# Patch embedding copied by column and kept off memory for the first two batches, weight loads ahead of the store, twenty early expert blocks

## The diff under test

- The image is copied into patch order in halves of one patch column (ScalarE the first half, VectorE the second), three column buffers in turn, two columns ahead of the transposes, instead of the whole image at once after the attention weights. The attention weights are staged in another place and prepared behind the column loop. TensorE runs 24 small products before the loop.
- Batches 0 and 1 get their first rows (class token, patches, text) by transfers straight into hA; the patches by one transfer for each column and batch. All batches' embeddings go to the token rows in memory in 16 transfers, without the scratch tensor in between.
- Within a step the fast weights, and those slow weights whose staging buffer was freed in an earlier step, are loaded before the store of the step instead of behind it.
- 20 early blocks instead of 16. The table for them is made in the step before the last, and the first tile's loads, staging and transposes lie in the last step; the work between the early blocks is moved by about one block.

```diff
-        SOON_PAIR, SOON = 5, 16
+        WARM_START = 24
+        SOON_PAIR, SOON = 5, 20
...
-        wqk_in = stage_s[:, 0:3 * 256].rearrange("p (g c) -> p g c", g=3)
...
+        wqk_in = scratch[:, S_WIN:S_WIN + 3 * 256].rearrange("p (g c) -> p g c", g=3)
...
+        XROWS = 3 * PS // 2
+
+        def patch_half(w, h):
+
+            src = xp3.rearrange("p (i w j) -> p i w j", w=GRID, j=PS)[:, h * XROWS:(h + 1) * XROWS, w, :]
+            return xq3[:, w % 3, h * XROWS * PS:(h + 1) * XROWS * PS].rearrange("p (i j) -> p i j", j=PS), src
...
-            sp.dma_start(hd3[:, 0, :], cls[0].to_broadcast([B, C])).then_inc(s_hd, 16)
-            sp.dma_start(hd3[:, 1 + NPATCH:T, :], txt).then_inc(s_hd, 16)
...
+            for b in range(2):
+                sp.dma_start(hA[b][0:1, 0, :], cls[0]).then_inc(hA_new[b], 16)
+                sp.dma_start(hA[b][1 + NPATCH:HT, 0, :], txt[b, 0:HT - 1 - NPATCH, :]).then_inc(hA_new[b], 16)
+                sp.dma_start(hA[b][0:HT, 1, :], txt[b, HT - 1 - NPATCH:TXT, :]).then_inc(hA_new[b], 16)
...
+            sp.dma_start(hd3[:, 0, :], cls[0].to_broadcast([B, C])).then_inc(s_hd, 16)
+            for w in range(GRID):
+                sp.wait_ge(emb_ok, w + 1)
+                for b in range(2):
+                    sp.dma_start(hA[b][1 + w:2 + w + (GRID - 1) * GRID:GRID, 0, :],
+                                 emb[GRID * b:GRID * b + GRID, w, :]).then_inc(hA_new[b], 16)
+                if w == 1:
+                    sp.dma_start(hd3[:, 1 + NPATCH:T, :], txt).then_inc(s_hd, 16)
+
+            for b in range(B):
+                sp.dma_start(hd3[b, 1:1 + NPATCH, :].rearrange("(h w) c -> h (w c)", h=GRID),
+                             emb[GRID * b:GRID * b + GRID].rearrange("p w c -> p (w c)")).then_inc(s_hd, 16)
             load_slow(0, slice(0, 2), slow_up_in)
             load_slow(0, slice(2, 3), slow_down_in)
-
-            sp.wait_ge(emb_ok, GRID)
-            hdp = hd3[:, 1:1 + NPATCH, :].rearrange("b (h w) c -> b h w c", h=GRID)
-            sp.dma_start(emb_dram, emb).then_inc(s_emb_st, 16)
-            sp.wait_ge(s_emb_st, 16)
-            sp.dma_start(hd3[:, 1:1 + NPATCH, :], emb_dram.rearrange("(b h) w c -> b (h w) c", h=GRID)).then_inc(s_hd, 16)
-            sp.wait_ge(s_hd, 64)
...
+            def fill_rows():
+
+                sp.dma_start(slots_dram[E * CAP:SPARE, :].rearrange("(k p) c -> p k c", p=128),
+                             empty[:].unsqueeze(1).to_broadcast([128, 8, ROW])).then_inc(s_dummy, 16)
+                sp.dma_start(out[N:N + 128, :], empty[:, 0:C]).then_inc(s_dummy, 16)
...
-                if b >= 2:
-                    sp.wait_ge(xn_ok, n(b, 2))
+                if b == 2:
+                    sp.wait_ge(s_hd, 16 * (B + 3))
+                sp.wait_ge(xn_ok, n(b, 2))
                 load_rows(hA[b % 2], b, hA_in[b % 2])
...
+            def load_weights(s, ahead):
+
+                e = SLOW_UP_AT.get(s)
+                if on(e) and ahead == (UP_AT_OF[e - 1] < s):
+                    sp.wait_ge(up_prep, e)
+                    load_slow(e, slice(0, 2), slow_up_in)
+                e = SLOW_DOWN_AT.get(s)
+                if on(e) and ahead == (DOWN_AT_OF[e - 1] < s):
+                    sp.wait_ge(down_prep, e)
+                    load_slow(e, slice(2, 3), slow_down_in)
+                e = FAST_AT.get(s)
+                if on(e) and ahead:
+                    if e == 1:
+                        sp.wait_ge(a_pre, PRE_STAGE)
+                        sp.wait_ge(t_pre, PRE_T)
+                        sp.wait_ge(v_pre, PRE_V)
+                        sp.wait_ge(g_pre, PRE_G)
+                    else:
+                        sp.wait_ge(hebb_down_in[(e - 2) % 2], 16 * turns(e - 2, 2))
+                        sp.wait_ge(hebb_up_in[(e - 2) % 2], 32 * turns(e - 2, 2))
+                    load_fast(e)
+
             def step(s):
                 a2, f, g, r1 = (batch(s, o) for o in (-2, 0, 1, 3))
-                if on(a2):
+                if on(a2) and a2 >= 2:
                     load_hA(a2)
                 if on(r1):
                     load_hR(r1)
@@ -475,53 +517,30 @@
                     else:
                         sp.wait_ge(s_zero, 16 * NBUF)
                     spread_heads(f)
+                if s == 1:
+                    fill_rows()
                 if on(g):
                     sp.wait_ge(mT_ok, n(g))
                     settle(sp)
                     for h in range(2):
                         sp.dma_start(qpack[g % NBUF][96 + h:97 + h].rearrange("h p (a t) -> h (p a) t", a=2).bitcast(F32),
                                      mT[NH * h:NH * h + NH, :].bitcast(F32)).then_inc(m_in[g % NBUF], 16)
+                load_weights(s, True)
+                if s == LAST:
+                    sp.wait_ge(tab_ok, 1)
+                    sp.wait_ge(sc_done, 128 * SOON_PAIR)
+                    for r in range(4):
+                        load_tile(r, r, False)
                 if on(r1):
                     store_out(r1)
-                if s == 0:
-                    sp.wait_ge(a_pre, PRE_STAGE)
-                    sp.wait_ge(t_pre, PRE_T)
-                    sp.wait_ge(v_pre, PRE_V)
-                    sp.wait_ge(g_pre, PRE_G)
-                e = SLOW_UP_AT.get(s)
-                if on(e):
-                    sp.wait_ge(up_prep, e)
-                    load_slow(e, slice(0, 2), slow_up_in)
-                e = SLOW_DOWN_AT.get(s)
-                if on(e):
-                    sp.wait_ge(down_prep, e)
-                    load_slow(e, slice(2, 3), slow_down_in)
-                e = FAST_AT.get(s)
-                if on(e):
-                    if e > 1:
-                        sp.wait_ge(hebb_down_in[(e - 2) % 2], 16 * turns(e - 2, 2))
-                        sp.wait_ge(hebb_up_in[(e - 2) % 2], 32 * turns(e - 2, 2))
-                    load_fast(e)
+                load_weights(s, False)
 
...
+            keep_warm(WARM_START)
+
+            def transpose_patches(w):
+                banks = pS if w % 2 == 0 else (pQ, pR)
+                if w > 1:
+                    pe.wait_ge(patch_ta, w - 1)
+                    pe.wait_ge(patch_tv, w - 1)
+                pe.wait_ge(patch_xa, w + 1)
+                for k in range(KC):
+                    if k == KC // 2:
+                        pe.wait_ge(patch_xv, w + 1)
+                    last = tr(banks[k // 3][:, (k % 3) * NTOK:(k % 3 + 1) * NTOK], xq3[:, w % 3, k * 128:(k + 1) * 128],
+                              ident[0:NTOK, 0:NTOK])
+                last.then_inc(patch_tr, 1)
+
+            transpose_patches(0)
+            for w in range(GRID):
+                if w + 1 < GRID:
+                    transpose_patches(w + 1)
...
+                    if u == 10 and s == LAST:
+                        pe.wait_ge(tab_ok, 1)
+                        transpose_slots(0, 0, 0, False)
...
+            def split_patches(w):
+
+                dst, src = patch_half(w, 0)
+                sc.copy(dst, src).then_inc(patch_xa, 1)
+
+            act.wait_ge(s_x[0], 16)
+            act.wait_ge(s_x[1], 16)
+            split_patches(0)
+            split_patches(1)
             for w in range(GRID):
                 act.wait_ge(patch_tr, w + 1)
                 if w > 1:
                     act.wait_ge(patch_mm, w - 1)
                 bank = pS[0] if w % 2 == 0 else pQ
...
+                    split_patches(w + 2)
+                if w == 3:
+                    act.wait_ge(s_wq, 16 * 5)
+                    sc.copy(wqk_in[:, :, C:256], wqk_in[:, :, CA:C]).then_inc(a_pre, 1)
+                    sc.copy(wv_in[:, :, C:256], wv_in[:, :, CA:C]).then_inc(a_pre, 1)
+                    act.wait_ge(a_pre, 1)
+                    sc.mul(wqk_in[0:64], wqk_in[0:64], SCALE).then_inc(a_pre, 1)
...
+            def split_patches(w):
+
+                dst, src = patch_half(w, 1)
+                v.tensor_copy(dst, src).then_inc(patch_xv, 1)
+
+            dve.wait_ge(s_x[1], 16)
+            dve.wait_ge(s_x[2], 16)
+            split_patches(0)
+            split_patches(1)
...
-                    if s == LAST and u in (0, 3, 7):
-                        if u == 0:
-                            dve.wait_ge(cnt_cp, 1)
-                            dve.wait_ge(pv_ok[(UNITS - 1) % UR], un(B - 2, UNITS - 1))
-                        lists_soon((0, 3, 7).index(u))
+                    if s == LAST and u in (3, 4):
+                        if u == 3:
+                            dve.wait_ge(tab_ok, 1)
...
-                        dve.wait_ge(hA_in[p2 % 2], 32 * turns(p2, 2))
+                        if p2 < 2:
+                            dve.wait_ge(hA_new[p2], 16 * (3 + GRID))
+                        else:
+                            dve.wait_ge(hA_in[p2 % 2], 32 * (p2 // 2))
...
+                    if s == LAST - 1 and u >= 9:
+                        if u == 9:
+                            dve.wait_ge(cnt_cp, 1)
```

(173 more changed lines are left out.)

250 lines of the change are left out of this document (77 added, 173 removed).

## What the kernel has to compute

```python
# x (16,3,112,112), txt (16,128,192); P = 16, so 7 x 7 patches of 3*16*16 = 768 values each
patches = _patchify(x)                                   # (16, 49, 768)
emb = jnp.einsum('blk,ke->ble', patches, W) + b          # (16, 49, 192)
h = jnp.concatenate([cls, emb, txt], axis=1)             # (16, 178, 192)
h = h + attention(layernorm(h))                          # 12 heads of 16
h = h + moe(layernorm(h))                                # 8 experts, hidden 768, top 2 of 8
# moe: W1 = w_fast1 + m_gate1 * w_slow1 + h_fast1, W2 likewise; relu squared between them
```

## The kernel as it stood

| | |
|---|---|
| median of 3 runs | 731.2 us |
| profiled execution: its own time, its span | 723.4 us, 721.2 us |
| TensorE matmul busy | 604.4 us, 84% |
| VectorE, ScalarE, GpSimd busy | 412.9, 303.6, 281.9 us |
| mean granted TensorE clock | 0.854 |
| moved by DMA | 73.84 MB, mean 102 GB/s |
| issue of one short transfer on the SyncE queue (0.62 us and 0.61 us for the first two of the token rows) | about 0.6 us |
| the chain that ended last | PE 44%, DMA 22%, SyncE queue 15% |

### Its profile

The page is one execution under the profiler, slowest core; times in us unless marked ns, Lnnn a source line. Parts: engine busy times, 40 slices in busy tenths (PEclk is TensorE's granted clock), DMA queues, the critical chain, the costliest instruction groups (busy, mean ns, idle before and its releaser), DMA issues.

```text
span 721.2 us, 15078 instructions
## 1 busy us (share of the span) xinstructions
PE 604.4 (84%) x4444; PEld 503.3 (70%) x4445; DVE 412.9 (57%) x1195; ACT 303.6 (42%) x959; POOL 281.9 (39%) x390
## 2 busy tenths in 40 slices
PE   0750679997988999999897986988879999999991
PEld 0750576775766767766675755888869999999991
DVE  0342525565687676788765554647745555555551
ACT  1300214353564553565453333544425555544450
POOL 6021011243137273655535263265733333333332
PEclk9985565596899795899778588999999999999997
DMA  9582466766457475575726332133242222232221
GB/s 265 187 180 75 128 172 119 196 119 140 128 115 158 97 200 99 127 198 128 158 81 153 72 71 62 12 70 54 55 93 41 41 42 43 44 44 44 44 23 17
DMA packets 75666, 73.84 MB, mean 102 GB/s; under 512 B 16858, under 2 KB 64562, under 8 KB 75554
## 3 DMA queue, kind: packets, MB, share of 16 engines
q1 hardware_dynamic: 48696, 52.66, 27.4%
q0 software_dynamic: 25536, 19.66, 18.9%
q10 hardware_dynamic: 1376, 0.82, 0.6%
HBM read 45.42 MB, written 16.55 MB: 86 GB/s over the span
## 4 chain that ended last, share of the span: by engine, by line
PE 44%; DMA 22%; SPq 15%; issue 6%; DVE 6%; ACT 3%; POOL 2%; DVEq 1%; ACTq 0%; POOLq 0%
PE pQ L814 8%; DMA out_rows<-probs,gate_row 6%; PE pQ L688 5%; DMA hA<-h_tokens 4%; SPq L462 4%; PE pS L803 4%; PE pS L656 4%; PE pS L798 4%; PE pT L798 3%; DMA kdiag<-qk_lo 3%; SPq L411 3%; SPq L431 3%; PE pT L670 3%; PE pT L593 2%; PE pV L626 2%
## 5 line engine op out<-in xcount | busy, mean ns | idle before, releaser
L968 ACT ACTIVATE probs<-pT 89x356 f32<-89x356 f32 x192 | 88.7, 464 | 169.6 <-PE pT L670 166.4
L1739 POOL DMA_INDIRECT out_rows<-probs,gate_row x52 | 89.1, 1713 | 153.0 <-DVE probs L1508 68.8
L1399 DVE TENSOR_REDUCE mx<-pS 89x2 f32<-89x356 f32 x192 | 96.3, 521 | 54.6 <-PE pS L656 52.7
L814 PE MATMUL pQ<-experts,vboth 128*128 x624 | 112.4, 330 | 0.9 <-DVE vboth L1503 0.9
L814 PEld LDWEIGHTS pQ<-experts,vboth 128*128 128x128 f32 x624 | 101.8, 192 | 2.1 <-issue 1.5
L656 PE MATMUL pS<-kdiag,qpack 96*89 96x356 f32 x192 | 82.5, 434 | 23.9 <-DMA kdiag<-qk_lo 16.3
L1489 DVE TENSOR_TENSOR vboth<-stage_s 128x384 f32<-128x384 f32 x104 | 57.7, 558 | 64.5 <-ACT stage_s L1041 64.5
L670 PE MATMUL pT<-qpack,kdiag 98*89 98x178 f32 x384 | 75.9, 294 | 1.6 <-DMA qpack<-mT 1.1
L1623 POOL DMA_INDIRECT slots<-slot_rows,rowi x64 | 68.0, 1063 | 21.3 <-issue 20.4
L670 PEld LDWEIGHTS pT<-qpack,kdiag 98*89 98x89 f32 x384 | 67.4, 194 | 8.8 <-issue 3.4
L798 PE MATMUL pS<-vboth,up_w 128*128 128x128 f32 x312 | 63.9, 288 | 5.9 <-issue 2.8
(11 more groups left out here) (272 smaller groups left out, 1237.1 us busy)
## 6 DMA issues: line engine op xcount, KB each, us to landing
xs<-slots SPq DMA_DIRECT2D x52, 97.0 KB, 2.0
experts<-in_L_ffn_w_fast SPq DMA_DIRECT2D x8, 576.0 KB
stage_s<-in_L_ffn_w_slow SPq DMA_DIRECT2D x8, 576.0 KB, 5.8
experts<-in_L_ffn_h_fast POOLq DMA_DIRECT2D x8, 576.0 KB, 8.2
qpack<-qk_hi SPq DMA_DIRECT2D x32, 133.5 KB
kdiag<-qk_hi SPq DMA_DIRECT2D x64, 66.8 KB
experts<-in_L_ffn_w_fast SPq DMA_DIRECT2D x8, 384.0 KB
stage_s<-in_L_ffn_w_slow SPq DMA_DIRECT2D x8, 384.0 KB
```

Of the source, the lines that this page charges most:

```text
L814: last = mm(pQ[:, 0:C], hid[par][:, k * 128:(k + 1) * 128], experts[:, bass.ds(ew, 1), c0:c0 + C].rearrange("p a w -> p (a w)"), start=(k ...
L968: sc.activation(probs[:, u % UR].rearrange("p h t -> p (h t)"), pT[u % 2][0:HT, 0:2 * T], ACT.Exp).then_inc(ex_ok[u % UR], 1)
L1399: v.tensor_reduce(mx[:, :, pp, a], pS[u % 2][0:HT, 0:2 * T].rearrange("p (h t) -> p h t", h=2), AX.X, ALU.max).then_inc(mx_ok[u % UR], 1)
L1739: g.indirect_dma_start(out, bass.IndirectOffsetOnAxis(ap=gate_row[r][:, 1:2].bitcast(U32), axis=0), ygate[r % 2], None, compute_op=ALU.add ...
```

## Expected

Before the first step a serial chain, not any engine, was taken to bound the kernel. From 731 us, 18 for the start, 8 for the steps and 9 for the hand-over were subtracted: 696 us, range 682 to 714.

## Measured

New time over old: 0.950, so faster.

The changed kernel takes 696.5 us (median of 4, 688.7 to 703.8), the kernel before on the same chip 729.8 us (727.9 to 733.1): ratio 0.950, 95% interval 0.941 to 0.960. The profiled execution is the longest of the four, 703.8 us with a span of 701.9 us, against 723.4 and 721.2 us before, so the pair of traces shows 19.3 us of the 33 us.

What follows compares the result with a forecast made beforehand.

Steps and rivals of the forecast that it cites:

- the hand-over to the expert blocks: Last step and early blocks: first tile and staging moved, four more blocks cover late scatters and lists; 9 us gained.
- The start: Before the first step: first layer norm near 42 us, 23 us earlier, 5 us given back; net 18 us gained.
- the column loop: Prologue: not waiting for attention weights or whole image, it starts near 15 us, ends near 36; length stays 21 us.
- the 5 us of lead given back to the transfers: Prologue: expert 0's loads, which used to run in the gap, now meet the first steps, costing 5 us.
- its rival: SyncE queue falls behind, holds head spreads; start's 18 us gained, 1.5 us lost per step, 740 us; slower over 1%: 0.03.
- The order inside the step: Attention steps: weights issued before the store are some 3 us further along when rows are asked for; net 8 us gained.
- the loads of hA: In the steps: hA's load, issued behind the weights, takes 10.66 us; it was to gain 2 us each time.
- five such pieces: Chain of waits in the steps: the hA load shows about five times, 2 us each, 10 us before the deduction.

## Afterwards

### Why the prediction came out right, and which of its steps did not

The forecast was 696 us, and 696.5 was measured, against 729.8 for the kernel before beside it; but the total came out by errors of opposite sign in its three terms.

- **The main cause is the hand-over to the expert blocks.** It was forecast at 9 us, from TensorE's idle time around the second table and the first hand-over. Put alone into the kernel before, it gives 711.3 us against 726.4, 15.1 us of the 33; the ratio of the two, 0.9745, makes it 18.5 us (8 to 30). From the last attention step to the end the traces need 310.0 us before and 294.2 after, with 13 of the 16 us in TensorE's waits (21.3 us to 8.4); no other part has a stage of the traces that is as steady (310 to 314 us in three traces with the old hand-over, 293.9 to 294.6 in four with the new). Most of that hangs on the twenty early blocks: with 16 and everything else changed the stretch is 305.9 us, with one wait of 10.2 us for the tile that needs the second table, and the kernel takes 708.3 us against 728.9 for the kernel before (ratio 0.972, where the whole change has 0.950). The mechanism was right and the size was not: TensorE's idle 6 us near the second table and some 3 us at the first tile were counted (7.6 us of waits for tiles), while the waits for the last batches' transposes between the early blocks (3.5 us), for a projection in the last step (2.8 us) and for the second tile's staging (2.0 us) were not.
- **The start was forecast at 18 us net and is worth about 4.** Put alone into the kernel before, it gives 722.5 us against 726.4 (ratio 0.9952, 0.991 to 1.000). Two steps of the term failed. First, the column loop was to start near 15 us and end near 36 once it no longer waited for the attention weights. Its transposes start at 16.6 us, but the second half of the first column is copied only at 19.13 us, the patch weights land only at 22.65 us, and the first products run at a granted clock of 0.50 to 0.62 where it was 1.00 before; the last column comes at 43.3 instead of 45.5 us. Secondly, the 5 us of lead given back to the transfers were too few: the first norm does start at 48.5 instead of 65.5 us, as the round trip of 20 us became 5, but the first spread of the heads is issued at 71.7 instead of 75.8 us. SyncE stands in front of it, with 16 stores of embeddings, weights and a bias, and then waits 8.7 us for the fill of 8 spare rows that batch 2 needs, which lands together with the 768 KB of the bias (70.8 and 70.7 us). With the fill moved into the column loop and the bias behind the spread, the spread is issued at 61.2 us and TensorE's first scores start at 74.0 instead of 79.3 us; which of the two moves did it was not tried, and that the kernel's end moves is not shown (690.1 us, ratio 0.955 against 0.950). The forecast had named this queue in its rival; it took the lead, but did not slow the steps (317.8 us after, 317.3 before).
- The Trainium skill says on its page "DMA: Bandwidth & Descriptors", in "Anatomy of one DMA — SWDGE (gpsimd) path", that DMA engines do not wait on semaphores: any wait happens on the issuing sequencer before dispatch. By that rule, a transfer that is ready stays behind one that isn't; the traces agree, with the spread issued 14.5 us after the first halves of queries and keys began to be written (57.2 and 71.7 us).
- **The order inside the step was forecast at 8 us, and is worth 8 to 22.** Put alone into the kernel before it measured 720.9 against 728.9, 8.1 us by medians, but the ratio 0.9785 (0.970 to 0.987) makes it 15.7 us (9 to 22), so the 8.1 is no confirmation. Taken back out of the changed kernel, three executions took 707.4 to 711.4 us and one 695.2, against 688.7 to 703.8 for the changed kernel. The step that failed is the wait: the loads of hA were to wait less, but with the order alone VectorE's wait for hA goes only from 18.7 to 17.2 us, and it is 18.6 in the changed kernel. The forecast also counted five such pieces in the chain of waits; between 90 and 411 us it has three long ones (10.66, 10.17 and 9.57 us). In its place TensorE's wait for the spread keys falls from 8.1 to 1.6 us between 120 and 390 us, while its wait for VectorE's row maxima (`mx`) grows from 7.1 to 11.5; all its waits in the steps fall by 3.3 us. The rest of the gain lies in TensorE's busy time, which goes with the granted clock (0.79 over the steps before, 0.80 with the order alone), and its cause stays open. Whether the shorter wait comes from the weights ahead of the store on SyncE or from the scatters and Hebbian loads on GpSimd was not tried.
- **The sum.** Alone, the three parts give 15.1 + 3.9 + 8.1 = 27.1 us by medians where the whole gives 33.3, and 18.5 + 3.5 + 15.7 = 37.7 us by ratios where the whole gives 36.2; the difference is within the scatter, and nothing shows that the parts help each other. An error of 14 us too much at the start was met by 6 to 10 us too little at the hand-over and by up to 8 us too little at the order. That the total was hit to half a microsecond is luck.
- **Why the pair of profiles misleads on the steps.** They need 317.3 us before and 317.8 after, as if the order did nothing. Apart from the first two and the last, a step takes 16.6 to 18.0 us where the granted clock is 1.00 and 23.8 to 28.7 where it is 0.61 to 0.71. With the old order four traces need 317 to 325 us, with the new one four need 304 to 318: one trace of each does not settle the 9 us between their means.

### What to carry to other kernels

After taking away a round trip, look for the queue that issues the next transfers: a lead at one engine is worth only what the issue order lets through, and a late prerequisite placed ahead of ready transfers can hold most of it. Look also at what was issued just before that prerequisite, as the small fill landed here together with the large bias. A loop freed of one input waits for its next one, so list when all its inputs land or are copied before pricing the gain. A wait that disappears can come back under another name (here 6.5 us less for the keys, 4.4 us more for the row maxima), so add up all waits of the stage. Where early work is to cover a table that comes late, count how many blocks it must cover; four more were worth about 12 us in this arrangement.

### What the runs showed of the hardware that was not expected

TensorE can be busy all the time at the lower clock. Two steps of the changed kernel (length, busy time of PE, PEld, DVE, ACT and POOL, granted clock, DMA share, GB/s):

```profile
120.87:142.84 21.97, 21.97 (x115) 15.48 (x115) 12.84 (x27) 8.77 (x24) 3.78 (x6) 0.50 0.69 158
...
189.76:206.92 17.16, 15.98 (x140) 12.05 (x139) 14.26 (x50) 10.53 (x31) 4.63 (x16) 1.00 0.68 182
```

In the first TensorE is busy for the whole 21.97 us and is granted 0.50, 1.2 GHz; in the second it is busy for 93% of the time at 1.00, 2.4 GHz, with 140 products instead of 115. The clock was not low all along before the first: it averages 0.74 from 90 to 100 us. It is 0.71 from 100 to 105 us, where TensorE waits 2.7 us twice (until 100.4 and 103.5 us), and then 0.50 from 105 to 146 us, although TensorE is busy throughout. The step has 0.50 from end to end in all four kernels whose steps were tabled: before, changed, order put back, and fill and second bias moved. The Trainium skill, page "TensorE: Matmul & The Clock Gate", section "Part 1: The HAM clock gate (the "warmup" mystery)", says that the default state is throttled and that activity releases the throttle. The second step agrees; the first, with 22 us of unbroken busy time at 0.50, does not, and here the measurement decides. As the products' ends are modelled, "busy" may hide gaps inside; that was not tried.
